# Rows of the last two expert tiles added from SBUF by 0/1 products

**Profile.** The page is one execution under the profiler, slowest core; times in us unless marked ns, Lnnn a source line. Parts: engine busy times, 40 slices in busy tenths (PEclk is TensorE's granted clock), DMA queues, the critical chain, the costliest instruction groups (busy, mean ns, idle before and its releaser), DMA issues. The chain is left out here.

```text
span 842.2 us, 11373 instructions
## 1 busy us (share of the span) xinstructions
PE 760.2 (90%) x3947; PEld 556.4 (66%) x3956; DVE 536.6 (64%) x1307; ACT 265.0 (31%) x414; POOL 214.6 (25%) x188
## 2 busy tenths in 40 slices
PE   5898999989999999999999498997866999999964
PEld 4422332467788888887456387686644999999954
DVE  4597997268545545556799999997775343343426
ACT  2454767544334434343580211122220000000000
POOL 4470000032223223230030001965002343444310
PEclk9988999989999999999999799999978999999985
DMA  8594000110111111140123007000018899999824
GB/s 288 147 213 91 2 3 3 38 38 20 51 43 56 37 56 39 55 151 1 38 81 105 3 1 205 21 1 1 2 50 301 278 354 337 351 337 348 298 78 146
DMA packets 38035, 98.27 MB, mean 117 GB/s; under 512 B 5262, under 2 KB 18246, under 8 KB 37030
## 3 DMA queue, kind: packets, MB, share of 16 engines
q1 hardware_dynamic: 33894, 87.91, 32.5%
q0 software_dynamic: 3648, 9.38, 2.9%
q10 hardware_dynamic: 448, 0.39, 0.2%
HBM read 84.17 MB, written 13.69 MB: 116 GB/s over the span
## 5 line engine op out<-in xcount | busy, mean ns | idle before, releaser
L1317 PE MATMUL psum<-xr,wr 128*128 128x512 f32 x600 | 146.3, 394 | 1.0 <-DVE arena L1941 1.0
L1317 PEld LDWEIGHTS psum<-xr,wr 128*128 128x128 f32 x600 | 114.2, 191 | 25.6 <-issue 1.7
L707 POOL TENSOR_TENSOR wr<-ring,wr 128x512 fp32r<-128x512 f32 (+1 forms) x50 | 55.1, 1123 | 260.6 <-ACT wr L873 260.6
L1791 DVE TENSOR_REDUCE small<-psum 128x1 f32<-128x512 f32 x128 | 81.0, 684 | 13.2 <-PE psum L1196 12.5
L1630 PEld LDWEIGHTS psum<-arena 128*128 128x128 f32 x700 | 83.5, 192 | 3.3 <-issue 1.5
L1630 PE MATMUL psum<-arena 128*128 128x128 f32 x700 | 83.9, 275 | 1.1 <-ACT arena L1084 1.1
L1640 PE MATMUL psum<-arena 128*128 128x256 f32 x350 | 83.1, 385 | 1.9 <-DVE arena L2408 1.9
L2397 DVE TENSOR_SCALAR arena<-psum,arena 128x256 f32<-128x256 f32 x35 | 16.9, 484 | 102.7 <-PE psum L1640 102.7
L1328 PE MATMUL psum<-hr,wr 128*128 128x512 f32 x300 | 76.6, 391 | 0.9 <-DVE hr L1878 0.9
L852 ACT ACTIVATE arena<-psum 128x1024 f32<-128x1024 f32 x64 | 63.2, 1023 | 31.2 <-PE psum L1206 30.4
L1904 DVE TENSOR_TENSOR hid<-hid,psum 128x512 f32<-128x512 f32 x50 | 34.4, 687 | 60.2 <-ACT hid L879 60.0
(11 more groups left out here) (372 smaller groups left out, 1168.8 us busy)
## 6 DMA issues: line engine op xcount, KB each, us to landing
arena<-in_w1u SPq DMA_DIRECT2D x35, 642.5 KB, 6.0
arena<-in_w1d SPq DMA_DIRECT2D x35, 640.0 KB, 5.5
ring<-in_w SPq DMA_DIRECT2D x25, 384.0 KB, 3.0
part_scratch<-arena SPq DMA_DIRECT2D x12, 256.0 KB, 4.1
arena<-z_scratch SPq DMA_DIRECT2D x8, 384.0 KB, 6.5
arena<-part_scratch SPq DMA_DIRECT2D x9, 256.0 KB, 7.7
qkv_scratch<-arena SPq DMA_DIRECT2D x4, 512.0 KB, 2.8
arena<-qkv_scratch SPq DMA_DIRECT2D x4, 512.0 KB, 4.0
```

The costliest lines, as they stand in the source:

```text
L707: pool.tensor_tensor(wr0[:, k, LO, part], ring0[:, k, part], wr0[:, k, HI, part], ALU.subtract).then_inc(s["w0_lo"], 1)
L1317: ins = pe.matmul(bank[2 * b + m][:, :], wr0[:, k, w, lo:lo + P], xr[:, x, f, half(b)], start=(f == 0 and (w, x) == PARTS[0]), stop=(f == ...
L1791: dve.tensor_reduce(nm[:, g % 2, at16:at16 + 1], full("scores", n), AX, ALU.max, negate=True).then_inc(s["bank_free"], 1)
```

**Old kernel.**

| | before |
|---|---|
| time, median of 3 runs | 844.11 us (843.14 to 847.79) |
| profiled execution: its own time | 844.6 us |
| profiled execution: span | 842.2 us |
| TensorE matmul busy | 760.2 us (90%) |
| VectorE busy | 536.6 us (64%) |
| GpSimd busy | 214.6 us (25%) |
| mean granted TensorE clock | 0.956 |
| up products of the 35 tiles (L1630), matmul busy | 83.9 us |
| down products of the 35 tiles (L1640), matmul busy | 83.1 us |

**Computes.**

```python
logits = jnp.einsum('bsh,he->bse', x, Wr) + br
top_vals, top_idx = jax.lax.top_k(jax.nn.softmax(logits, axis=-1), 3)
ew = jax.nn.softmax(top_vals, axis=-1)
out = jnp.zeros_like(x)
for e in range(12):
    sel = top_idx == e
    w_e = jnp.sum(jnp.where(sel, ew, 0.0)) / jnp.maximum(sel.sum(), 1)
    h = jax.nn.relu(x @ w1[e] + b1[e]) @ w2[e] + b2[e]
    out = out + sel.any(-1)[..., None] * (w_e * h)
pooled = out.mean(axis=1)
phi = jax.nn.sigmoid(jax.nn.relu(pooled @ Wp1 + bp1) @ Wp2 + bp2)
return out * (1.0 - (phi > 0.7)[:, :, None] * 0.8)
```

**Patch.**

- SyncE writes zeros over the first 3,072 rows of `z_dram` once, by four transfers from `w_a0`, which GpSimd has set to zero; they count on the semaphore `ld_wp` with the two loads ahead of them.
- The rows of tiles 33 and 34 aren't scattered. SyncE loads `z_dram` back when tile 32 and those before it have landed.
- VectorE makes a 0/1 matrix for each of the two tiles and each of the eight token tiles (`last_hot`), in the tile loop behind the activations of tiles 3 and 4; the row numbers are made behind tile 2.
- TensorE adds `last_hot` times `yb` to the bias product in the same bank: 16 more products. The bias products of the last four token tiles are moved ahead of the down product of tile 34.

```diff
@@ sync
             load("ld_wp", b2, a["b2"])
+            sp.wait_ge(s["pads"], 2)
+            whole = z_dram[0:K1 * TOK].rearrange("(p n) d -> p (n d)", p=P)
+            width = w_a0.shape[1]
+            for n in range(K1 * TOK * D // (P * width)):
+                load("ld_wp", whole[:, n * width:(n + 1) * width], w_a0[:, :])
...
             for u in range(3):
-                sp.wait_ge(s[f"y_out{u}"], 16 * ((NT1 - 1 - u) // 3 + 1))
+                sp.wait_ge(s[f"y_out{u}"], 16 * ((NT1 - NLAST - 1 - u) // 3 + 1))
@@ gpsimd
             pool.memset(cin[:, :, :, 0:CONV - 1], 0.0).then_inc(s["pads"], 1)
+            pool.memset(w_a0[:, :], 0.0).then_inc(s["pads"], 1)
...
-                scatter(r)
+                if r < NT1 - NLAST:
+                    scatter(r)
@@ tensor
+            def bias_rows(i):
+                pe.matmul(bank[4 + i // 2][:, i % 2 * D:(i % 2 + 1) * D], wmT[:, tile(i)], b2,
+                          start=(i % 2 == 0), stop=False, skip_group_check=True)
...
                 if r + 2 < NT1:
                     gathered(r + 2)
+                if r == NT1 - 1:
+                    pe.wait_ge(s["ld_wp"], 16 * LD_WP)
+                    for i in range(NT // 2, NT):
+                        bias_rows(i)
                 down1(r)
 
-            pe.wait_ge(s["ld_wp"], 32)
             pe.wait_ge(s["act1"], NT1)
-            for m in range(NT // 2):
-                for x in range(2):
-                    ins = pe.matmul(bank[4 + m][:, x * D:(x + 1) * D], wmT[:, tile(2 * m + x)], b2,
-                                    start=True, stop=True)
-                ins.then_inc(s["routing_pe"], 1)
+            pe.wait_ge(s["routed"], 10 + NLAST)
+            for i in range(NT):
+                if i < NT // 2:
+                    bias_rows(i)
+                for n in range(NLAST):
+                    r = NT1 - NLAST + n
+                    pe.wait_ge(s["y1"], r + 1)
+                    ins = pe.matmul(bank[4 + i // 2][:, i % 2 * D:(i % 2 + 1) * D], last_hot[:, n, i, :], yb[:, r % 3, :],
+                                    start=False, stop=(n == NLAST - 1), skip_group_check=True)
+                if i % 2:
+                    ins.then_inc(s["routing_pe"], 1)
@@ vector
+            def last_tokens():
+                last = slice(NT1 - NLAST, NT1)
+                ch.link(dve.tensor_copy(last_tok, tok_i[:, last]))
+                ch.link(dve.tensor_tensor(last_tok, last_tok, empty[:, last], ALU.add))
+                dve.tensor_tensor(last_at, last_tok.unsqueeze(2).broadcast_to((P, NLAST, NT)),
+                                  consts[:, STEP:STEP + NT].unsqueeze(1).broadcast_to((P, NLAST, NT)), ALU.subtract)\
+                   .then_inc(s["routed"], 1)
+
+            def last_one_hot(n):
+                dve.wait_ge(s["routed"], 10)
+                dve.tensor_tensor(last_hot[:, n], consts[:, IOTA:IOTA + P].unsqueeze(1).broadcast_to((P, NT, P)),
+                                  last_at[:, n].unsqueeze(2).broadcast_to((P, NT, P)), ALU.is_equal)\
+                   .then_inc(s["routed"], 1)
...
                 ins.then_inc(s["act1"], 1)
+                if r == 2:
+                    last_tokens()
+                if 3 <= r < 3 + NLAST:
+                    last_one_hot(r - 3)
```

More of the change, by code:

```diff
@@ L60 @@
 NXG = 5
+NLAST = 2
+LD_WP = 2 + K1 * TOK * D // (P * (6 * P + D + KD * D))
 NW = 4
@@ L429, in program @@
         tile_val = carve(NP1 * NT1).bitcast(BF16).rearrange("p (m x r) -> p m x r", m=NP1, x=2)
+        last_hot = arena[:, at[0] - NP1 * P // 2 - NP1 * NT1:][:, 0:NLAST * TOK].rearrange("p (n t k) -> p n t k", n=NLAST, t=NT)
+        assert NLAST * TOK <= NP1 * P // 2 + NP1 * NT1
         tile_hot = carve(NP1 * NT1 // 2).bitcast(BF16).rearrange("p (m r) -> p m r", m=NP1)
@@ L447, in program @@
         sums = carve(E1)
+        last_tok = carve(NLAST)
+        last_at = carve(NLAST * NT).rearrange("p (n t) -> p n t", n=NLAST)
         pooled = carve(KD * B).rearrange("p (k b) -> p k b", k=KD)
@@ L2307, in _ @@
             dve.memset(wmp[:, :, E1:P], 0.0)
-            dve.wait_ge(s["ld_wp"], 32)
+            dve.wait_ge(s["ld_wp"], 16 * LD_WP)
             ch.link(dve.tensor_scalar(wp2b, ident[:, :], 0.0, wp[:, KD * P:KD * P + 1], ALU.mult, ALU.add))
```

**After the run.** Run time went down by 1.1%.

The kernel takes 836.49 us (median of 8 runs, 830.92 to 840.50); beside it the kernel before took 844.35 us (8 runs, 843.14 to 847.91). The ratio is 0.989, 95% interval 0.9858 to 0.9922: 6.6 to 12.0 us less. The medians differ by 7.9 us.

What follows compares the result with a forecast made beforehand. The end was set by a chain through DRAM, then by TensorE: twenty products to 820.2 us, adds to 823.2, pooling to 824.5, 8 us earlier than before. Forecast 836.2 us, between 833.5 and 840.

Steps and rivals of the forecast that it cites:

- The main cause: Behind the tile loop: z loads wait only for the tile two earlier; first pair at 810.32 us, before 820.71.
- TensorE takes over: After the last down product: twenty products end at 820.2 us, adds near 823.2, pooling products near 824.5.
- The filled gap: Before the last down product: four bias products go into 1.92 us idle; that product may take 2.3 us, not 4.08.
- The cost: Tile loop and load queue: small; 2.83 us VectorE idle fits one one-hot build, clears go out between 460.32 and 505.50.
- The way to no gain: Last down product and twenty products at slow rate end near 830 us, time about 845.5; within 0.5% had chance 0.11.

**Why the prediction was right.**

The forecast was 836.2 us, and 836.49 were measured; the mechanism and the main terms of the sum held too, step by step.

- **The main cause.** The load of the scattered rows back from DRAM left the chain that sets the end. It had to wait until the last tile's scatter had landed, 9.3 us behind the start of weighting tile 33's rows; now it waits for tile 32 alone and leaves 1.1 us ahead of that point. The first add moved from 13.7 to 6.9 us, and the end of the span from 35.2 to 27.2 us behind it (called the tail below): 8.0 us, close to the 7.9 us between the medians. With the loads early and the two tiles added by products, but the four bias products not moved, the tail was already down to 29.6 us, 5.6 less than before; moving these products brought the other 2.4. With the loads alone held back until tile 34's rows were weighted, the adds waited for loads again and the tail was 31.7 us instead of 27.2.
- **TensorE takes over.** Behind the last down product stand twenty products: four bias products and sixteen with the 0/1 matrices (one-hot products). The prediction put the first add 6.9 us behind tile 33's rows (813.9 - 807.0 us), the last of the twenty products at 13.2, the end of the adds at 16.2 and that of the pooling products at 17.5 us. Measured: 6.9, 12.9, 15.7 and 17.6 us. A product took 0.44 us (20 in 8.80 us) where the sum had 0.456, and a pair's adds about 2.1 where it had 2.2; the last pooling products ended 1.8 us behind the adds (1.9 before the change) where it had 1.3. These misses cancel: that the end of the pooling came out within 0.1 us is luck. The first two pairs wait for TensorE, the last two only for VectorE's own adds.
- **The filled gap.** It was said that four bias products would fill the gap ahead of the last down product and that this product would then take 2.3 us instead of 4.08: it took 2.40, at a granted clock of 1.00 instead of 0.58. With these bias products put back behind the down product it took 4.08 us again, and the tail 29.6 us. No scatter ran beside it then, so the scatter is not what makes it slow; the slow stretch goes with the gap. A gap as long doesn't always bring one (last section), so how often other executions pay for it is not shown. That TensorE runs at 2.4 GHz only while it is kept busy, and at 1.2 GHz else, is what the Trainium skill says too (TensorE: Matmul & The Clock Gate, Part 1: The HAM clock gate); the two levels granted in this case (1.00 without the gap; 0.50 while the adds of the kernel before ran) agree.
- **The two parts need each other.** Filling the gap in the old kernel, with all scatters kept, brought 0.7 us of tail, no more than the loads' landing differs between runs; in the changed kernel the same move brings 2.4 us (29.6 - 27.2), since there the adds wait for TensorE and not for the loads.
- **The cost.** It was said to be hidden. The one-hot builds took 1.22 us each out of 2.83 us of VectorE's idle time, the tile loop took 172.4 us against 172.6, and the clears went out in a gap of some 45 us. That the clears and builds cost nothing was read from these traces; they weren't timed by themselves.
- **What the prediction left out.** Executions differ by several us ahead of the changed part: the changed kernel's eight runs lie between 830.9 and 840.5 us. The profile of after is 13.1 us shorter, but 5.1 of these lie ahead of tile 33, 4.7 of them in the first 158 us, which the change doesn't touch. They aren't its gain.

The way to no gain that the prediction named, products at the slow clock that would end near 830 us instead of 820, didn't come: the clock stood at 1.00 from the last down product to the last one-hot product. Nor did it come with the gap left open: there only the down product was slow, and the products behind it ran at 1.00 for 10.2 us.

**What to carry to other kernels.**

Where a loop ends in a scatter to DRAM and a load back, ask which part of the result must go that way: keeping the last pieces in SBUF and adding them by products lets the load start early and run under work that is there anyway. The Trainium skill gives the general rule (DMA: Bandwidth & Descriptors, Rules for kernel authors): issue a transfer early, compute, and wait for it late; here the loads left 8.0 us ahead of the first add that uses them, and no add waited for them. Keep as many pieces as are needed to take the load off the chain and no more: here one tile, with the filled gap, brought 6.4 us and the second 1.6, and with two no add waits for a load any more; a third wasn't tried.

**What the runs showed of the hardware.**

- A gap of 1.92 us in TensorE's work came ahead of a slow stretch in both kernels that had it: the down product of five parts took 4.08 us at a mean granted clock of 0.58, and 2.40 us at 1.00 in the four where bias products filled it. The gap alone doesn't decide it. Earlier in each run TensorE idles 1.9 us ahead of a group of 32 matmuls. In five of the six profiles, the kernel before among them, the group then took 3.81 us at a clock of 1.00; in the kernel with only the bias products moved it took 5.44 us, at 0.68 over its first 3.8 us. The changed kernel, then that one:

```profile
577.36 3.81 PE L1524 MATMUL psum<-hid,arena 128*128 128x128 f32 x32 [1.91 <-DVE hid L2269]
```

```profile
582.67 5.44 PE L1511 MATMUL psum<-hid,arena 128*128 128x128 f32 x32 [1.91 <-DVE hid L2250]
```

What decides it is open.

- The same eight loads of 384 KB don't land alike. The second pair was first added 7.43 us behind the issue with one tile, 7.85 us in the kernel before, 8.06 us with the loads held back, and 8.87 us with only the bias products moved, each time right behind a wait for the loads. What sets this is open.
